# Feature-major node pass, 24 places for finished rows and 53 early scattered units in a two-layer graph network kernel

**Trace summary.** How to read it: one execution, slowest core, us unless ns; L and a number is a source line. 1 busy time by engine, 2 the same in 40 slices (tenths; PEclk the granted TensorE clock), 3 DMA queues, 4 the chain that set the end, 5 groups by cost and what they waited for, 6 DMA issues and landing times. The chain is left out here.

```text
span 3478.1 us, 49454 instructions
## 1 busy us (share of the span) xinstructions
PE 2805.5 (81%) x13076; PEld 1449.9 (42%) x13076; DVE 2770.3 (80%) x4488; ACT 1693.0 (49%) x3638; POOL 2154.2 (62%) x1964
## 2 busy tenths in 40 slices
PE   5776888888888887996899996567666388888887
PEld 0002344545445555442344442344443244445454
DVE  8994788898888876564466665999998499999997
ACT  5664555555555541442455553333333366666665
POOL 6777777777777774777000001888887775555555
PEclk9998988898898975998899998887887789898988
DMA  7784233232333322642333333666666344444442
GB/s 223 247 250 125 82 88 88 87 91 87 88 88 90 86 61 64 193 129 87 102 109 110 110 110 98 194 202 199 199 202 191 99 143 137 137 136 136 141 131 81
DMA packets 351673, 453.83 MB, mean 130 GB/s; under 512 B 84215, under 2 KB 185318, under 8 KB 351466
## 3 DMA queue, kind: packets, MB, share of 16 engines
q10 hardware_dynamic: 166014, 258.72, 23.0%
q1 hardware_dynamic: 122732, 133.74, 12.0%
q0 software_dynamic: 62720, 58.88, 7.4%
HBM read 287.97 MB, written 168.59 MB: 131 GB/s over the span
## 5 line engine op out<-in xcount | busy, mean ns | idle before, releaser
L462 POOL DMA_INDIRECT Gr<-in_x,gidx x784 | 837.5, 1068 | 257.7 <-issue 231.0
L1426 POOL DMA_INDIRECT Gr<-y_rows,gidx x392 | 494.7, 1262 | 614.0 <-DMA gidx<-in_src_groups 494.8
L1437 POOL DMA_INDIRECT out_rows<-Oe,sidx x392 | 427.3, 1090 | 273.4 <-ACT Oe L1501 178.4
L1119 ACT ACTIVATE R<-ps,b1c 128x512 f32<-128x512 f32 x294 | 202.1, 690 | 348.8 <-PE ps L1230 333.3
L1230 PE MATMUL ps<-XT,w 64*128 64x512 f32 x1176 | 293.8, 618 | 0.0
L1219 PE MATMUL ps<-R,w 128*64 128x512 f32 x1176 | 286.4, 608 | 1.2 <-ACT R L1119 0.7
L1168 DVE TENSOR_SCALAR R<-ps,b1c 128x512 f32<-128x512 f32 x294 | 220.6, 751 | 82.2 <-PE ps L1230 77.0
L1082 POOL DMA_INDIRECT z_rows<-late,late_idx x208 | 202.3, 972 | 106.7 <-issue 65.8
L778 DVE TENSOR_TENSOR_SCAN GM<-ps,GM,X_nodes 128x512 f32<-128x512 f32 x194 | 246.7, 1276 | 9.3 <-DVE X_nodes L828 7.0
L578 PE MATMUL ps<-HT,wlr 128*128 128x512 f32 x392 | 234.4, 729 | 21.6 <-ACT HH L665 19.6
L563 PEld LDWEIGHTS ps<-wfq,GM 128*128 128x128 f32 x1568 | 235.4, 238 | 15.0 <-issue 14.7
(11 more groups left out here) (226 smaller groups left out, 6744.8 us busy)
## 6 DMA issues: line engine op xcount, KB each, us to landing
X_nodes<-in_x ACTq DMA_DIRECT2D x196, 256.0 KB, 3.2
X_edges<-x_ends ACTq DMA_DIRECT2D x196, 256.0 KB, 2.8
z_rows<-hn ACTq DMA_DIRECT2D x98, 256.0 KB, 2.1
x_ends<-Gr SPq DMA_DIRECT2D x98, 256.0 KB, 2.3
Zt<-z_rows SPq DMA_DIRECT2D x98, 256.0 KB
y_rows<-Y SPq DMA_DIRECT2D x98, 256.0 KB
Y_nodes<-y_rows ACTq DMA_DIRECT2D x98, 256.0 KB, 3.1
out_rows<-On ACTq DMA_DIRECT2D x98, 256.0 KB
```

Of the source, the lines that this page charges most:

```text
L462: eng.indirect_dma_start(out=Gr[:, t.slot(), 2 * g + side, :], out_offset=None, in_=a["x"], in_offset=bass.IndirectOffsetOnAxis(ap=gidx[:, ...
L1119: eng.activation(R[:, t.slot(1, 2), 0, k], pH[2 * k][:, :], ACT.Relu, bias=b1c[:, k:k + 1]).then_inc(relu_a, 1)
L1426: eng.indirect_dma_start(out=Gr[:, i % RING, g, :], out_offset=None, in_=y_rows, in_offset=bass.IndirectOffsetOnAxis(ap=gidx[:, EU - 1 - i ...
L1437: eng.indirect_dma_start(out=out, out_offset=bass.IndirectOffsetOnAxis(ap=sidx[:, i, g:g + 1], axis=0), in_=Oe[:, i % RING, g, :], in_offs ...
```

**Old kernel.**

| what | before |
|---|---|
| device time, median of 3 | 3469.36 us (3466.82 to 3469.38) |
| profiled execution | 3479.84 us, its span 3478.1 us |
| TensorE (PE) matmul busy | 2805.5 us, 81% |
| VectorE (DVE) busy | 2770.3 us, 80% |
| ScalarE (ACT) busy | 1693.0 us, 49% |
| GpSimd (POOL) busy | 2154.2 us, 62% |
| mean granted TensorE clock, share of full speed | 0.881 |
| DMA | 453.83 MB, mean 130 GB/s |

**Task.**

```python
def reference(x, src, dst, edge_attr_64, ...):      # x: 100000 x 64, 50000 edges sorted by dst
    def _L0_gnn_ref(x, edge_index, ...):
        x2 = _gatv2(x, edge_index, W_l, b_l, W_r, b_r, att, bias_gat)
        x = x + x2
        x = _batch_norm(x, gamma1, beta1)
        ff = jax.nn.relu(x @ W1 + b1) @ W2 + b2
        x = x + ff
        return _batch_norm(x, gamma2, beta2)

    def _L1_gnn_ref(node_features, edge_features, W_kernel, W_bias, We_kernel, We_bias, senders, receivers):
        proj = node_features @ W_kernel + W_bias
        h, Q, K, V = jnp.split(proj, 4, axis=-1)
        edges = Q[receivers] + K[senders] + (edge_features @ We_kernel + We_bias)
        eta = jax.nn.sigmoid(edges)
        return h + jax.ops.segment_sum(eta * V[senders], receivers, num_segments=num_nodes)

    h = jnp.maximum(_layernorm(x, axis=-1), 0.0)
    x = x + _L0_gnn_ref(h, edge_index, ...)
    h = jnp.maximum(_layernorm(x, axis=-1), 0.0)
    x = x + _L1_gnn_ref(h, edge_attr_64, ..., src, dst)
    return x
```

**Modification.** In stage three each node tile is also stored feature-major, to `y_cols`. In stage four's node pass that form is loaded a step ahead, ScalarE applies the second batch norm's scale and shift to it in place (in this form they are one value per partition), TensorE turns it back into PSUM by four transposes, and VectorE adds x from there. The three VectorE operations of before (times scale, plus x, plus shift) become one. In the edge pass, value and key are made by one matmul over both weight blocks, with the query accumulated into the upper half; exponent and logarithm of the gate work on partitions 64 to 127. Finished rows have 24 places in place of four. EARLY_UNITS goes from 46 to 53.

```diff
@@ -35,7 +35,7 @@
 GROUPS = 4
 UNIT = P * GROUPS
 RING = 4
-EARLY_UNITS = 46
+EARLY_UNITS = 53
 FAR = float(1 << 22)
 EPS = 1e-5
 NEG_SLOPE = 0.2
...
@@ -1060,6 +1062,7 @@
                                           Y[:, t.slot(4)].rearrange("p (u f) -> p u f", u=2)
                                           ).then_inc(y_stored[t.slot(4)], 16)
                         else:
+                            eng.dma_start(y_cols[i - ET], YT[:, t.slot(4)]).then_inc(cols_stored[t.slot(4)], 16)
                             eng.dma_start(tiles(y_rows)[i - ET], Y[:, t.slot(4)]
                                           ).then_inc(y_stored[t.slot(4)], 16)
 
...
@@ -1295,14 +1300,18 @@
             HS = sb(c, "HS", [P, RING, UNIT])
             HD = sb(c, "HD", [P, RING, UNIT])
             sm = sb(c, "sm", [P, RING, UNIT])
-            EX = sb(c, "EX", [D, 2, UNIT])
-            SP = sb(c, "SP", [D, 2, UNIT])
+            EX = sb(c, "EX", [P, 2, UNIT])[D:P]
+            SP = sb(c, "SP", [P, 2, UNIT])[D:P]
             GT = sb(c, "GT", [D, 2, UNIT])
             AG = sb(c, "AG", [P, RING, UNIT])
-            Oe = sb(c, "Oe", [P, RING, GROUPS, D])
+            HELD_OUT = 24
+            Oe = sb(c, "Oe", [P, HELD_OUT, GROUPS, D])
             fold2 = sb(c, "fold2", [1, 2, D])
-            pT, pE, pV, pO = ps[0:2], ps[2:4], ps[4:6], ps[6:8]
+            fold2t = sb(c, "fold2t", [1, 2, 2, D])
+            col2 = sb(c, "col2", [P, 2])
+            pT, pVE, pO = ps[0:2], ps[4:6], ps[6:8]
             pS, pD = ps[0], ps[1]
+            pY = ps[2:4]
 
             chain = sem(c, "chain4")
             var_ready = sem(c, "var_ready4")
...
@@ -1436,10 +1444,10 @@
                     for g in range(GROUPS):
                         eng.indirect_dma_start(
                             out=out, out_offset=bass.IndirectOffsetOnAxis(ap=sidx[:, i, g:g + 1], axis=0),
-                            in_=Oe[:, i % RING, g, :], in_offset=None, bounds_check=last_row,
-                            oob_is_err=False).then_inc(scattered[i % RING], 16)
-                for s in range(RING):
-                    eng.wait_ge(scattered[s], 16 * GROUPS * len(range(s, EU, RING)))
+                            in_=Oe[:, i % HELD_OUT, g, :], in_offset=None, bounds_check=last_row,
+                            oob_is_err=False).then_inc(scattered[i % HELD_OUT], 16)
+                for s in range(HELD_OUT):
+                    eng.wait_ge(scattered[s], 16 * GROUPS * len(range(s, EU, HELD_OUT)))
 
             @block.scalar
             def _(eng):
@@ -1448,27 +1456,36 @@
                 wc = a["L1_gnn_W_bias"].rearrange("(k d o) -> k d o", k=4, o=1)
                 eng.wait_ge(w_zeroed, 5)
                 for dst, src in ((whh[0:D, 0], Wk[:, 0:D]), (whh[D:P, 1], Wk[:, 0:D]),
-                                 (wke[0:D, :], Wk[:, 2 * D:3 * D]), (wke[D:P, :], a["L1_gnn_We_kernel"]),
-                                 (wq[0:D, :], Wk[:, D:2 * D]), (wv[0:D, :], Wk[:, 3 * D:4 * D]),
+                                 (wve[0:D, 1], Wk[:, 2 * D:3 * D]), (wve[D:P, 1], a["L1_gnn_We_kernel"]),
+                                 (wq[0:D, :], Wk[:, D:2 * D]), (wve[0:D, 0], Wk[:, 3 * D:4 * D]),
                                  (wo[0:D, :], Wk[:, 0:D]), (wag[0:D, :], a["ident"][0:D, 0:D]),
                                  (wag[D:D + 1, :], wb[:, 0:D])):
                     eng.dma_start(dst, src).then_inc(w_loaded, 16)
                 for j in range(ROWS):
                     eng.dma_start(bh[0:1, j, :], wb[:, 0:D]).then_inc(w_loaded, 16)
                 for i, src in enumerate((wc[1], wc[2], a["L1_gnn_We_bias"].rearrange("(d o) -> d o", o=1), wc[3])):
-                    eng.dma_start(bq[:, i:i + 1], src).then_inc(w_loaded, 16)
+                    eng.dma_start(be[:, i:i + 1] if i < 3 else bv[:, :], src).then_inc(w_loaded, 16)
 
                 eng.wait_ge(var_ready, 1)
                 eng.activation(st[:, 7], st[:, 3], ACT.Ln, bias=epsc[0:1, :]).then_inc(fold_rstd_ready, 1)
                 eng.wait_ge(fold_rstd_ready, 1)
                 eng.activation(st[:, 8], st[:, 7], ACT.Exp, scale=-0.5).then_inc(fold_rstd_ready, 1)
 
+                def load(t, lag):
+                    await_free(eng, n_.xf_ready, t, lag)
+                    for dst, src in ((n_.Y, y_cols), (n_.X, tiles(a["x"]))):
+                        eng.dma_start(dst[:, t.slot(lag)].rearrange("p j d -> p (j d)"),
+                                      src[t.unit(lag)]).then_inc(n_.loaded[t.slot(lag)], 16)
+
                 def nodes(t):
+                    if t.first(0):
+                        load(t, 0)
+                    if t.has(-1, NT):
+                        load(t, -1)
                     if t.has(0, NT):
-                        await_free(eng, n_.v2_ready, t, 0)
-                        for dst, src in ((n_.X, a["x"]), (n_.Y, y_rows)):
-                            eng.dma_start(dst[:, t.slot()].rearrange("p j d -> p (j d)"),
-                                          tiles(src)[t.unit()]).then_inc(n_.loaded[t.slot()], 16)
+                        y = n_.Y[:, t.slot()].rearrange("p j d -> p (j d)")
+                        await_slot(eng, n_.loaded, t, 0, 32)
+                        eng.activation(y, y, ACT.Identity, bias=col2[:, 1:2], scale=col2[:, 0:1]).then_inc(y_scaled, 1)
                     if t.has(4, NT):
                         await_unit(eng, turned, t, 4)
                         await_free(eng, proj_ready, t, 4)
@@ -1497,8 +1514,10 @@
                         mm.then_inc(x2_ready, 1)
                     if t.has(7, EU):
                         await_unit(eng, out_ready, t, 7)
-                        await_slot_free(eng, scattered, t, 7, 16 * GROUPS)
-                        eng.activation(Oe[:, t.slot(7)].rearrange("p g d -> p (g d)"),
+                        u = t.unit(7)
+                        if u >= HELD_OUT:
+                            eng.wait_ge(scattered[u % HELD_OUT], 16 * GROUPS * (u // HELD_OUT))
+                        eng.activation(Oe[:, u % HELD_OUT].rearrange("p g d -> p (g d)"),
                                        pO[t.slot(7, 2)][:, 0:GROUPS * D], ACT.Copy).then_inc(oe_ready, 1)
                     if t.has(0, EU):
                         i, s = t.unit(), t.slot()
@@ -1524,11 +1543,11 @@
                         s2 = t.slot(5, 2)
                         await_unit(eng, edge_ready, t, 5)
                         await_free(eng, softplus_ready, t, 5, 2)
-                        eng.activation(EX[:, s2], pE[s2][0:D, :], ACT.Exp,
+                        eng.activation(EX[:, s2], pVE[s2][D:P, :], ACT.Exp,
                                        bias=bt[:, 2:3], scale=-1.0).then_inc(ex_ready, 1)
                         await_unit(eng, ex_ready, t, 5)
                         await_free(eng, gate_ready, t, 5, 2)
-                        eng.activation(SP[:, s2], EX[:, s2], ACT.Ln, bias=ones[0:D, 0:1]
+                        eng.activation(SP[:, s2], EX[:, s2], ACT.Ln, bias=ones[D:P, 0:1]
                                        ).then_inc(softplus_ready, 1)
                         await_unit(eng, softplus_ready, t, 5)
                         await_free(eng, ms_ready, t, 5, 2)
...
@@ -1579,20 +1602,18 @@
                 eng.tensor_copy(live[:, :, 1], last[:, :, :]).then_inc(live_ready, 1)
 
                 def nodes(t):
-                    if t.has(2, NT):
-                        await_slot(eng, n_.loaded, t, 2, 32)
-                        if not t.first(2):
-                            await_unit(eng, n_.v2_ready, t, 3)
-                        eng.tensor_tensor(n_.v1[:, :, :], n_.Y[:, t.slot(2)],
-                                          sc2b[:, :].unsqueeze(1).to_broadcast([P, ROWS, D]),
-                                          ALU.mult).then_inc(n_.v1_ready, 1)
                     if t.has(6, NT):
                         await_unit(eng, proj_ready, t, 6)
                         await_slot_free(eng, rows_stored, t, 6)
                         eng.tensor_tensor(On[:, t.slot(6)], n_.xf[:, t.slot(6)].rearrange("p j d -> p (j d)"),
                                           pO[t.slot(6, 2)][:, :], ALU.add).then_inc(on_ready, 1)
                     if t.has(2, NT):
-                        plus_x(eng, t, n_)
+                        await_slot(eng, n_.loaded, t, 2, 32)
+                        await_unit(eng, y_turned, t, 2)
+                        await_free(eng, on_ready, t, 2)
+                        eng.tensor_tensor(n_.xf[:, t.slot(2)].rearrange("p j d -> p (j d)"),
+                                          n_.X[:, t.slot(2)].rearrange("p j d -> p (j d)"),
+                                          pY[t.slot(2, 2)][:, :], ALU.add).then_inc(n_.xf_ready, 1)
                     if t.has(4, NT):
                         await_unit(eng, n_.rstd_ready, t, 4)
                         await_unit(eng, n_.xc_ready, t, 4)
@@ -1602,11 +1623,9 @@
                             in1=n_.rstd[:, t.slot(4)].unsqueeze(2).to_broadcast([P, ROWS, D]),
```

(61 more changed lines are left out.)

**Outcome.** The kernel now needs 5.0% less time.

The changed kernel takes 3296.43 us (median of four, 3294.23 to 3296.87) against 3469.37 us: ratio 0.9497, 95% interval 0.9481 to 0.9514, which is 173 us less.

The account below looks back on a forecast made before the run. It took TensorE and loads to bound the node pass, VectorE the edge units, with ScalarE's wait for places and TensorE's for late scatters shrinking: 3469 - 73 - 45 - 21 = 3330 us, range 3290 to 3372 us.

Parts of the forecast that it names:

- The node pass: Stage four's node pass: 4.9 us a tile falls to about 4.15, 73 us less over 98 tiles.
- The end of the wait for a place: Edge pass: with 24 places ScalarE's 46.4 us wait for a free place goes, 45 us less.
- The places would last 179 us: Edge pass: 24 places hold about 179 us of work at 7.45 us a unit, until the gathers end.
- hold the tile at 4.15 us: Stage four's node pass: TensorE and the wait for loads issued one step ahead set about 4.15 us a tile.
- The floor that the prediction named itself: Stage four's node pass: VectorE's six remaining operations at 0.61 us each take 3.7 us a tile.
- The loads one step ahead: Stage four's node pass: waiting for these loads, together with TensorE, holds the tile at about 4.15 us.
- The slower outcome that was feared: Node pass becomes a load, scale and turn chain, 6.4 us a tile, costing 147 us: 3550 us; slower, chance 0.03.
- The edge unit: Edge pass: a unit takes 7.45 us, the figure used to size the 24 places.
- The merged matmul: Edge pass: merging is off the path, since VectorE bounds those units; no gain counted.
- The early units: Stages one and three: 28 fewer late scatters and 28 extra early ones, net 21 us less.
- 36 less 14: TensorE's stage three wait for late scatters shortens by 36 us; stage one's end moves by some 14 us.

**Why the prediction was right in kind and short in size.**

The main cause of the 173 us is a pair: the shorter node pass (107 us in the trace) and the 24 places, which let the edge pass run on while GpSimd still gathers. The node pass put alone on the kernel before gained 40 us, the places alone 49 us, the 53 early units alone 14 us, some 104 us in all. Together with the merged matmul they gave 173 us. With the places cut back to four the changed kernel took 3399.39 us, 103 us more, and ScalarE stood 107.8 us for a free place. No run put the node pass last; taken off the 3418.61 us of the places alone, the early units' 14 us and the merged matmul's 7 us leave some 100 us for it, an estimate.

The prediction added the two as separate terms and said nothing of the wait for a place growing as the node pass shrinks. Its sum held because both were in the change: the 24 places took away the grown wait too. The measured time lies 6 us inside the lower end of its range.

- **The end of the wait for a place, forecast at 45 us, was right.** The 46.4 us wait is gone. The places would last 179 us, the prediction said. In the changed kernel the first scatter began 141 us after the first finished rows (2572.1 to 2713.6), when 20 units had been written, so 24 places hold with a few left over.
- **The node pass was mis-sized, 73 us forecast and 107 us measured.** The step that failed is that TensorE and the loads issued one step ahead would hold the tile at 4.15 us. The floor that the prediction named itself, VectorE's six operations at 0.61 us, 3.7 us, was the better number: the tile took 3.75 us and VectorE was busy for 291.6 of 300 us. TensorE's work had been costed at the clock of the pass before. There it was busy for 274.7 of 400 us at a granted clock of 0.82, some 3.3 us a tile, and 0.73 us for the transposes makes 4.1 us. With the transposes in it was busy for 255.0 of 300 us at 1.00, 3.2 us a tile, and the mean of its large matmul fell from 801 to 642 ns. The Trainium skill's page TensorE: Matmul & The Clock Gate says under What's actually happening that the throttled state is the default and activity releases it. The traces agree: with more TensorE work in a shorter pass the clock went from a mix of 1.2 and 2.4 GHz to 2.4 GHz throughout. In the edge pass, where a run changed little but TensorE's work, two matmuls in place of the merged one brought the granted clock from 0.87 to 0.92 (2750 to 3150 us).
- **The loads one step ahead did not bind, by little.** ScalarE waited 85.7 of 300 us for them, at most 1.9 us at a time, beside 191.5 us of work. VectorE's idle time was 8.4 us. DMA was busy at a share of 0.84. The slower outcome that was feared, 6.4 us a tile, was far off.
- **The edge unit was taken as fixed at 7.45 us, and it fell.** Without the wait for a place the finished rows came every 7.41 us before and every 7.21 us after. The merged matmul was called off the path because VectorE bounds the units. VectorE did bound them, but before it idled 9.4 of 400 us (2800 to 3200 us), mostly for TensorE, and after 0.1 us. With two matmuls put back the edge pass was 9.8 us longer. The places alone took another 11 us out of the kernel before beyond the wait itself, but only 3 us in the kernel with the merged matmul, so the two gains overlap; why the places bring any of it was not tested.
- **The early units were somewhat over-sized:** 21 us forecast, 17.9 us in the trace, 14 us (9 to 20) when changed alone. The mechanism was as told: TensorE's wait fell from 41.4 to 6.2 us, and the start of the late scatters moved from 1392.4 to 1408.9. (The prediction's own 36 less 14 makes 22, not 21.)
- **Missing from the sum was GpSimd as the next limit.** Its gathers and scatters now run from 2137.4 to 3281.3 us without a pause. Leaving out 98 of 392 scatters gained only 6 to 9 us, because VectorE's pass ends at nearly the same time. This is why the merged matmul's 9.8 us in the edge pass shortened the stage by only 2.8 us.

Two misses upwards, 34 us in the node pass and 21 us in the edge pass, and 2 us in the starts of the passes, less 3 us in the early units and 5 us at the end, turn the forecast 139 us into some 188 us between the traces. The medians differ by 173 us, so the forecast time was 34 us too high.

**What to carry to other kernels.**

When a pass is followed by one that hands its results to a queue still busy with earlier work, shortening the first only lengthens the wait; ask how many results the second must hold until that queue is free, and size its buffers for it, before putting a price on the first. Value such a pair together: each alone was worth 40 and 49 us, and taking the buffers away again cost 103 us. After a gain like this look at once for the engine that no longer waits for anyone, here GpSimd, for it caps the next gain; and where added work may raise TensorE's clock, don't cost it at the old one alone: take the count of VectorE's operations as the other bound.

**What the runs showed of the hardware.**

A gather on GpSimd took longer beside VectorE's work, and how much longer went with the kind of that work, while VectorE's own operations on 128x512 in the node pass stayed near 680 ns. In stage four GpSimd's groups of instructions show this: in the node pass of before (2170 to 2650 us), then while VectorE stood still before the scatters (2740 to 2770 us).

```profile
L1426 POOL DMA_INDIRECT Gr<-y_rows,gidx x295 | 390.3, 1323 | 89.9 <-issue 89.9
```

```profile
L1426 POOL DMA_INDIRECT Gr<-y_rows,gidx x23 | 23.2, 1009 | 7.0 <-issue 7.0
```

In the node pass of after (2170 to 2530 us), where three VectorE operations on SBUF alone have become one that adds x to what lies in PSUM:

```profile
L1434 POOL DMA_INDIRECT Gr<-y_rows,gidx x242 | 288.0, 1190 | 73.8 <-issue 73.8
```

So 1323 ns became 1190 ns although VectorE was nearly as busy (291.6 of 300 us against 397.2 of 400) and the DMA share was higher (0.84 against 0.63), and 1009 ns was the time with all other engines at rest. Beside the edge pass of the changed kernel, VectorE busy for 139.8 of 140 us, the mean was 1166 ns (2572 to 2712 us). All gathers of stage four, before, after, and with the node pass alone put on the kernel before:

```profile
L1426 POOL DMA_INDIRECT Gr<-y_rows,gidx x392: 1006/1404/1544, 2155.3 to 2768.1; - x196
```

```profile
L1434 POOL DMA_INDIRECT Gr<-y_rows,gidx x392: 1006/1012/1549, 2137.4 to 2712.3; - x196
```

```profile
L1434 POOL DMA_INDIRECT Gr<-y_rows,gidx x392: 1007/1013/1525, 2155.1 to 2718.9; - x196
```

They span 612.8, 574.9 and 563.8 us. This is why the node pass put alone still gained 40 us: its gathers ended 49 us sooner, of which 38 us came also with the edge pass running beside them, and 11 us only with the edge pass standing. The Trainium skill's page SBUF — State Buffer, under SBUF: two separate sides, says that VectorE and GpSimd share a pair of ports, and that a VectorE operation with two SBUF inputs can hold it for its whole length against a GpSimd operation that reads SBUF, which is then blocked. The traces agree in direction: five operations a tile on two SBUF tensors before and two after, beside faster gathers. No run here changed the operands alone, so the cause is not shown.
